# Layer 0 of a two-layer transformer: the query, key and value projection carried inside the attention stage

## What was changed

`phase_project` and its barrier are no longer called for layer 0. `phase_layer0` takes their place and that of `phase_attend0`. The projection of a batch is cut into eight steps: mean, variance, scaling, three products, the turning of the values, and a spare one, which in two batches carries one of the four products of W2 with the Hadamard matrix. Eleven slots run ahead of the first maxima: all of batch 0 but its spare one, and the first four of batch 1; two of the products of W2 follow them. After that group n carries slot n + 12, so that groups 0 to 51 carry the rest. Each step takes one bank of the ring of three, in its fixed order. TensorE issues the step behind the `values` of the second quarter of a group; VectorE reads the bank behind the group's 8th maximum and does its SBUF part behind the 12th; ScalarE has its part behind the first exponential of the third and of the fourth quarter; the second and third bfloat16 parts follow in the next group. The tiles of the projection are single or double now: `h` also holds the squares, and `swapped` the diagonal matrix.

```diff
-def phase_attend0(k, ins, qs, ks, vs, oscr):
+def phase_layer0(k, ins, qs, ks, vs, oscr):
...
+    MEAN, VAR, WIDE, PROD, TURN_V, SPARE = 0, 1, 2, 3, 6, 7
+    PRODS = DT + 1
+    PER = 8
+    AHEAD0 = 12
+    FIRST_SLOTS = [0, 1, 2, 3, 4, 5, 8, 6, 9, 10, 11]
...
+    def slot(n):
+        s = n + AHEAD0
+        return (s // PER, s % PER) if 0 <= s < PER * B else (0, None)
...
+    def step_of(b, step):
+        if step in (MEAN, VAR, WIDE, TURN_V):
+            return [(("mean", "var", "wide")[step] if step < PROD else "v", b)]
+        if step == SPARE:
+            return [("had", b + 1)] if b in (1, 2) else []
+        return [] if step is None else [("x", PRODS * b + step - PROD)]
...
+    ring = [entry for s in FIRST_SLOTS for entry in step_of(s // PER, s % PER)] + [("had", 0), ("had", 1)]
...
+            if m == 2 * L.R - 1:
+                ring += step_of(*slot(n))
...
+            read = {"top": s_top, "turned": s_turned, "mean": s_centred, "var": s_std, "wide": s_scaled,
+                    "x": s_free, "v": s_vpad, "had": s_w2h}[what]
+            pe.wait_ge(read, index + 1)
...
+                for n in range(NG):
+                    last_part(*slot(n - 1))
+                    if n % 4 == 0 and n // 4 > 0:
+                        prepare(n // 4 - 1)
+                    rest_of(*slot(n))
+                    if n + LAG < NG:
+                        chain(n + LAG)
...
+                def project(b, step)
...
+                    if step == VAR:
+                        pe.wait_ge(s_squared, b + 1)
+                    if step == WIDE:
+                        pe.wait_ge(s_diag, b + 1)
+                    if step == PROD:
+                        pe.wait_ge(s_h, b + 1)
+                    if step == TURN_V:
+                        pe.wait_ge(s_vT, b + 1)
+                    wait_bank(pe, entry[0])
+                    dst = bank(entry[0])
...
+                    elif step == VAR:
+                        for q in range(QT):
+                            for c in range(DT):
+                                mm = pe.matmul(dst[:, q:q + 1], h[:, c, q * P:(q + 1) * P], k.mean_of[:, 0:1],
+                                               start=(c == 0), stop=(c == DT - 1))
+                        mm.then_inc(s_var, 1)
...
+                    elif step == WIDE:
+                        pe.matmul(dst[:, :], ones[:, :], swapped[:, :], start=True, stop=True).then_inc(s_wide, 1)
...
+                    else:
+                        t = step - PROD
+                        for c in range(DT):
+                            lhs = wq[:, c, t * P:(t + 1) * P] if t < DT else wkv[:, c, :]
+                            mm = pe.matmul(dst[:, :], lhs, h[:, c, :], start=(c == 0), stop=(c == DT - 1))
+                        mm.then_inc(s_prod, 1)
...
+                        if kt == 1:
+                            project(*slot(n))
...
+                def norm_or_v(b, step):
+                    if step == MEAN:
+                        act.wait_ge(s_centred, b + 1)
+                        wait(act, s_prod, PRODS * b)
+                        act.activation(h[:, :, :], xc[:, :, :], ACT.Square).then_inc(s_squared, 1)
+                    if step == VAR:
+                        act.wait_ge(s_var, b + 1)
+                        act.activation(std[:, :], bank(("var", b))[:, 0:QT], ACT.Sqrt, bias=k.eps[:, 0:1]).then_inc(s_std, 1)
...
+                def first_part(b, step):
+                    if step in range(PROD, PROD + PRODS):
+                        m, r = PRODS * b + step - PROD, rows[step - PROD]
+                        act.wait_ge(s_rot, m + 1)
+                        if m >= 2:
+                            act.wait_ge(s_out[m % 2], stored(m - 2))
+                        act.copy(split[m % 2][0:r, 0, :], rot[m % 2][0:r, :]).then_inc(s_p1, 1)
...
+                            if kt == 0 and half == 0:
+                                second_part(*slot(n - 1))
...
+                            if kt == 2 and half == 0:
+                                norm_or_v(*slot(n))
+                            if kt == 3 and half == 0:
+                                first_part(*slot(n))
...
+                def of_bank(b, step):
+                    if step == MEAN:
+                        dve.wait_ge(s_mean, b + 1)
+                        wait(dve, s_h, b)
+                        mean2 = bank(("mean", b))[:, :].rearrange("p (o n) -> p o n", o=1).broadcast_to([P, DT, S])
+                        dve.tensor_tensor(xc[:, :, :], k.x[:, :, batch(b)], mean2, ALU.subtract).then_inc(s_centred, 1)
+                    if step == WIDE:
+                        dve.wait_ge(s_wide, b + 1)
+                        rstd2 = bank(("wide", b))[:, :].rearrange("p (o n) -> p o n", o=1).broadcast_to([P, DT, S])
+                        dve.tensor_tensor(xc[:, :, :], xc[:, :, :], rstd2, ALU.mult).then_inc(s_scaled, 1)
+                        dve.wait_ge(s_scaled, b + 1)
+                        for c in range(DT):
+                            last = dve.tensor_scalar(h[:, c, :], xc[:, c, :], k.mod_of(0, CA, c, b), k.mod_of(0, SA, c, b),
+                                                     ALU.mult, ALU.add)
+                        last.then_inc(s_h, 1)
...
+                        src = bank(("x", m))
+                        dve.wait_ge(s_prod, m + 1)
+                        wait(dve, s_rest, m - 1)
+                        wait(dve, s_rot, m)
+                        dve.stream_shuffle(swapped[0:r, :], src[0:r, :], HALF_TURN).then_inc(s_swap, 1)
+                        dve.tensor_tensor(rot[m % 2][0:r, :], src[0:r, :], cos[0:r, :], ALU.mult).then_inc(s_free, 1)
...
+                def of_rows(b, step):
+                    if step == VAR:
+                        dve.wait_ge(s_std, b + 1)
+                        dve.reciprocal(rstd[:, :], std[:, :]).then_inc(s_rstd, 1)
+                        dve.wait_ge(s_rstd, b + 1)
...
+                        dve.wait_ge(s_swap, m + 1)
+                        dve.tensor_tensor(swapped[0:r, :], swapped[0:r, :], sin[0:r, :], ALU.mult).then_inc(s_sin, 1)
+                        dve.wait_ge(s_free, m + 1)
+                        dve.wait_ge(s_sin, m + 1)
+                        dve.tensor_tensor(rot[m % 2][0:r, :], rot[m % 2][0:r, :], swapped[0:r, :], ALU.add).then_inc(s_rot, 1)
...
+                        if n + LAG < NG:
+                            maximum(n + LAG, m)
+                        if m == 2 * L.R - 1:
+                            of_bank(*slot(n))
+                        if m == 3 * L.R - 1:
+                            of_rows(*slot(n))
...
-            phase_project(k, L, ins, qs, ks, vs)
-            k.end_phase()
...
-                phase_attend0(k, ins, qs, ks, vs, oscr)
+                phase_layer0(k, ins, qs, ks, vs, oscr)
...
```

More of the change, by code:

```diff
@@ L736, in phase_attend0, with stored @@
     TU = UNITS // TILES
-    CLEARED = TILES * SLOTN + 3
-    ring = [("top", m) for m in range(UNITS)] + [("turned", 0)] + [("top", UNITS + m) for m in range(UNITS)]
+    CLEARED = TILES * SLOTN + 3 + 4
+    MEAN, VAR, WIDE, PROD, TURN_V, SPARE = 0, 1, 2, 3, 6, 7
[3 more added lines that the diff above has]
+    FIRST_SLOTS = [0, 1, 2, 3, 4, 5, 8, 6, 9, 10, 11]
+    rows = [P, P, KV]
+    REPEATS = [(0, 2, 3), (6, 1, 1)]
+    FIRST = [0, 3, 6, 7]
+    HALF_TURN = [i // L.HD * L.HD + (i + L.HD // 2) % L.HD for i in range(32)]
+    def slot(n):
+        s = n + AHEAD0
+        return (s // PER, s % PER) if 0 <= s < PER * B else (0, None)
+    def stored(m):
+        return 16 * sum(len(REPEATS) if i % PRODS < DT else PARTS for i in range(m % 2, m + 1, 2))
+    def step_of(b, step):
[5 more added lines that the diff above has]
+    ring = [entry for s in FIRST_SLOTS for entry in step_of(s // PER, s % PER)] + [("had", 0), ("had", 1)]
+    ring += [("top", m) for m in range(UNITS)] + [("turned", 0)] + [("top", UNITS + m) for m in range(UNITS)]
     for n in range(NG):
@@ L763, in phase_attend0 @@
         o = [sb(f"att0_o{w}", [P, S]) for w in range(2)]
+        wq, wkv, ones = sb("prj0_wq", [P, DT, D]), sb("prj0_wkv", [P, DT, 2 * KV]), sb("prj0_ones", [P, P])
+        cos, sin = sb("prj0_cos", [P, S]), sb("prj0_sin", [P, S])
+        h = sb("prj0_h", [P, DT, S])
+        xc = sb("prj0_centred", [P, DT, S])
+        std, rstd = sb("prj0_std", [P, QT]), sb("prj0_rstd", [P, QT])
+        swapped = sb("prj0_swapped", [P, S])
+        rot = [sb(f"prj0_rot{w}", [P, S]) for w in range(2)]
+        low = [sb(f"prj0_low{w}", [P, S]) for w in range(2)]
+        split = [sb(f"prj0_parts{w}", [P, PARTS, S], BF16) for w in range(2)]
+        vT, vpad = sb("prj0_vT", [P, S]), sb("prj0_vpad", [P, L.G, QT, VW])
         ps_s = [ps(f"att0_ps_s{n}", [P, HALF, S]) for n in range(2)]
@@ L775, in phase_attend0 @@
         s_w1, s_fly, s_high, s_low = (k.sem("att0_" + n) for n in ("w1_in", "fly", "w_high", "w_low"))
+        s_w, s_tables, s_w2, s_had, s_w2h = (k.sem("prj0_" + n) for n in (
```

(173 more changed lines are left out.)

43 lines of the change are left out of this document (32 added, 11 removed).

## The computation

```python
def _L0_attn_ref(x, Wq, Wk, Wv, Wo):        # x: 8 x 512 x 256 after the modulated layer norm
    H, KVH = (32, 8); D = E // H                 # 32 query heads, 8 key heads, D = 8
    Q = (x @ Wq.T).reshape(b, s, H, D)
    K = (x @ Wk.T).reshape(b, s, KVH, D)
    V = (x @ Wv.T).reshape(b, s, KVH, D)
    Q = _apply_rope(Q, cos, sin)
    K = _apply_rope(K, cos, sin)
    K = jnp.repeat(K, rep, axis=2)
    V = jnp.repeat(V, rep, axis=2)
    scores = jnp.einsum('bqhd,bkhd->bhqk', Q, K) / math.sqrt(D)
    probs = jax.nn.softmax(scores, axis=-1)
    out = jnp.einsum('bhqk,bkhd->bqhd', probs, V).reshape(b, s, H * D)
    return out @ Wo.T
```

## Baseline

| | us |
|---|---|
| median of 3 runs | 2710.67 |
| lowest and highest | 2706.02, 2747.99 |
| the profiled execution, its own time | 2709.85 |
| span of the profiled execution | 2708.0 |

### Its profile

How to read it: one execution, slowest core, us unless ns; L and a number is a source line. 1 busy time by engine, 2 the same in 40 slices (tenths; PEclk the granted TensorE clock), 3 DMA queues, 4 the chain that set the end, 5 groups by cost and what they waited for, 6 DMA issues and landing times. The chain is left out here.

```text
span 2708.0 us, 43742 instructions
## 1 busy us (share of the span) xinstructions
PE 2310.3 (85%) x16000; PEld 1491.2 (55%) x16000; DVE 1663.4 (61%) x2622; ACT 1205.3 (45%) x1731; POOL 865.4 (32%) x1226
## 2 busy tenths in 40 slices
PE   6758888888887799998995997878996999999952
PEld 4421221222121477775563765566775999999951
DVE  2768999999996533333763664553333666666634
ACT  1325888888887043442332333034542333333310
POOL 0441111111110022221443111006703666666556
PEclk9777999999999899999875999889997999999985
DMA  4452222222221200000233443430202222222124
GB/s 162 146 178 83 72 68 66 72 68 68 70 68 55 78 1 0 0 0 23 92 104 109 134 133 113 146 118 10 101 14 92 76 77 76 77 76 76 40 64 150
DMA packets 164917, 213.66 MB, mean 79 GB/s; under 512 B 24784, under 2 KB 123760, under 8 KB 161648
## 3 DMA queue, kind: packets, MB, share of 16 engines
q1 hardware_dynamic: 158576, 194.21, 22.1%
q0 software_dynamic: 6144, 16.79, 2.0%
HBM read 110.14 MB, written 99.61 MB: 77 GB/s over the span
## 5 line engine op out<-in xcount | busy, mean ns | idle before, releaser
L993 DVE TENSOR_REDUCE att_top<-att_ps_m 128x1 f32<-128x512 f32 x1024 | 635.6, 684 | 30.6 <-PE att_ps_m L903 29.5
L979 ACT ACTIVATE att_prob<-att_ps_s 128x1024 f32<-128x1024 f32 x512 | 502.9, 1024 | 94.1 <-PE att_ps_s L921 94.1
L903 PE MATMUL att_ps_m<-att_kx,att_qx 56*128 56x512 bf16 x1024 | 331.3, 393 | 87.4 <-DVE att_top L993 73.6
L921 PE MATMUL att_ps_s<-att_qx,att_kx 59*128 59x512 bf16 x1024 | 319.4, 387 | 2.1 <-ACT att_prob L979 1.8
L903 PEld LDWEIGHTS att_ps_m<-att_kx,att_qx 56*128 56x128 bf16 x1024 | 81.4, 93 | 421.8 <-DVE att_top L993 349.7
L2157 POOL TENSOR_TENSOR exp_hid_low<-exp_hid,exp_hid_high 128x256 fp32r<-128x256 f32 x320 | 245.5, 791 | 208.4 <-DVE exp_hid_high L2190 208.4
L933 PE MATMUL att_ps_o<-att_prob,att_v 128*32 128x512 f32 x2048 | 273.6, 606 | 0.8 <-ACT att_prob L979 0.5
L2190 DVE CAST exp_hid_high<-exp_hid 128x256 fp32r<-128x256 f32 x320 | 132.1, 424 | 135.5 <-ACT exp_hid L2120 133.8
L124 PE MATMUL exp_ps_h<-exp_x_low,exp_w_high 128*128 128x256 f32 x640 | 193.7, 303 | 2.8 <-POOL exp_w_low L2146 2.8
L2120 ACT ACTIVATE exp_hid<-exp_ps_h,exp_b 128x256 f32<-128x256 f32 x320 | 152.2, 476 | 87.7 <-PE exp_ps_h L126 80.2
L837 POOL TENSOR_TENSOR att_neg<-att_zero,att_top 128x16 f32<-128x16 f32 x64 | 14.2, 221 | 543.4 <-DVE att_top L993 543.4
(11 more groups left out here) (282 smaller groups left out, 5282.9 us busy)
## 6 DMA issues: line engine op xcount, KB each, us to landing
o_rows<-att_o SPq DMA_DIRECT2D x96, 256.0 KB, 2.2
exp_w<-in_exp_w SPq DMA_DIRECT2D x16, 1024.0 KB
att_qx<-q_parts SPq DMA_DIRECT2D x128, 112.0 KB
q_parts<-prj_parts SPq DMA_DIRECT2D x16, 768.0 KB, 3.6
att_qx<-q_parts SPq DMA_DIRECT2D x32, 384.0 KB
expert_rows<-row_zero SPq DMA_DIRECT2D x42, 256.0 KB, 3.0
exp_rows<-expert_rows SPq DMA_DIRECT2D x42, 256.0 KB
expert_out<-exp_y SPq DMA_DIRECT2D x40, 256.0 KB
```

Source lines behind the costliest of these rows:

```text
L903: pe.matmul(bank(step)[:, :], qx[u][lo:lo + DOT, jj, q * P:(q + 1) * P], kx[u][lo:lo + DOT, :], start=True, stop=True).then_inc(s_unit, 1)
L921: mm = pe.matmul(ps_s[half][:, j % HALF, :], kx[u][lo:lo + FULL, kt * P:(kt + 1) * P], qx[u][lo:lo + FULL, j // TILES, :], start=True, sto ...
L979: act.activation(prob[:, kt % 2, HALF * half:HALF * (half + 1), :], ps_s[half][:, :, :], ACT.Exp, scale=SCALE).then_inc(s_prob, 1)
L993: dve.tensor_reduce(top[n % 2][:, col:col + 1], bank(("top", UNITS * n + m))[:, :], AX.X, ALU.max).then_inc(s_top, 1)
```

## Timing with the edit

Run time went up by 3.8%.

| kernel | median us | lowest and highest | ratio to before, 95% interval |
|---|---|---|---|
| before (the 3 runs, and one beside the changed kernel) | 2727.65 | 2706.02, 2747.99 | |
| changed (4 runs) | 2818.74 | 2810.11, 2850.39 | 1.0382 [1.0241, 1.0524] |

The change makes the kernel slower by 3.8%. The runs of one kernel, before included, lie in two groups some 37 us apart, so the intervals are wide, and the ratios are taken over fast runs alone, so that they are not the quotients of the medians.

The account below looks back on a forecast made before the run. The prediction took VectorE to bound layer 0's attention and summed -121 us (early start) + 89 us (VectorE's work) + 45 us (waiting) = +13 us, giving 2724 us, between 2680 and 2765.

Parts of the forecast that it names:

- The early start: Layer 0 attention: maxima start near 85 us instead of 205.6 us, 121 us earlier, after about 33 us of first slots.
- VectorE's work in the groups: Layer 0 groups: VectorE keeps its projection work, some 13.5 us a batch; 89 us of 111 us go into the groups.
- the term for waiting: Layer 0 groups: waits for TensorE's steps and ScalarE's waits, together about 7 us a batch, 45 us over six and a half batches.
- ScalarE's waits: Layer 0 groups: waits for centred and rotated tiles, plus two 1.3 us table loads, within the 7 us a batch.
- the ring's part: Three banks hold at most about 1.9 us of maxima; waits 1.1 us a product, 2 variance, 1 mean and scaling.
- slow case: Layer 0 groups: if ScalarE's waits also hold up the scores, 12 us a batch are lost, about 2757 us.
- VectorE alone as the bound: Layer 0 attention is bound by VectorE, 606.3 of 623.0 us busy, with TensorE at 550 and ScalarE at 532 us.
- The rival that the ring of three banks: Follow-up runs' theory for the groups: 1.9 us float32 step behind the values, with three banks, is main cause; no chance given.

Follow-up runs that it names:

- both moves: Changed kernel with ScalarE's two projection pieces behind the second exponential of their quarter and TensorE's projection step two maxima earlier; median 2751.03 us, ratio 1.0201.

## Afterwards

### Why the prediction was wrong

The forecast was 2724 us, no measurable change; the kernel takes 2818.74 us, 3.8% more than before. The main cause is ScalarE's fixed order. Its pieces of the projection wait for VectorE or for a product of TensorE, in front of an exponential whose scores are ready; TensorE then cannot issue the next scores, the row maxima that are interleaved with them come late, and TensorE's granted clock falls. Moving these pieces behind the next exponential, with all work kept, cut a cycle of eight groups (one batch) from 116.0 to 105.7 us and the span from 2812.8 to 2747.8 us: 65.0 of the 104.8 us by which the change had lengthened it, 62%.

Point by point:

- **The early start was right.** Maxima at 85 us, 121 us earlier, were forecast; 86.27 us and 119.4 us were measured.
- **VectorE's work in the groups was right in kind and somewhat large.** Forecast were 13.5 us a batch, 89 us in all. Its busy time rises by 11.6 us a cycle of eight groups, over 6.5 cycles 75 us. Part of the gap is that the rotation's last sum took 0.69 us in the groups, where the old stage's mean was 1.09 us. With 4.2 us of this work left out, the cycle fell by 6.0 us: it is paid in full. (The 13.5 us were a slip, as 111 us over eight batches are 13.9 us; the sum used the 89 us.)
- **The step that failed is the term for waiting: 7 us a batch, 45 us in all.** It took ScalarE's waits as if they held up nothing. Measured is an idle VectorE of 24.8 us a cycle, against 1.55 us before: 23.3 us a cycle, 151 us over 6.5 cycles. With ScalarE's pieces placed later, 9.9 us of it went. With the 151 us for this term the sum is -119 + 75 + 151 = +107 us, and the spans differ by 104.8 us.
- **Within that term, the ring's part was sized nearly right.** This is the time in which VectorE runs out of maxima, three banks at most, while TensorE works on a projection step. Forecast were 1.1 us of waiting for a product, 2 for the variance, 1 each for mean and scaling, 7.3 us a batch. The trace has 1.6 us for each product and for the mean, 1.9 for the variance, 0.7 for the scaling, 9.0 us. Part of the gap is a misread row: the forecast took a step as two products of up to 0.83 us, but the row has two records for each product (64 for 32 products), and the step took 1.98 us.
- **ScalarE's waits were named and then priced at nothing.** All 7 us were already used up by the waits for TensorE's steps. In one cycle ScalarE waited 9.6 us for rotated tiles and 4.0 us for the centred one. The forecast's own slow case, 12 us a batch, put the right mechanism at half its size.
- **VectorE alone as the bound was wrong.** TensorE and ScalarE were busy for 88% and 85% of a group before. The group is a loop: maxima and scores interleaved on TensorE, exponentials, values, the next maxima. With ScalarE's pieces later, TensorE's step shortened by 0.85 us (half of each sum left out) made a product group 0.85 us shorter at the full granted clock, and VectorE's work shortened by 4.2 us a cycle took off 6.0 us. Both engines' added time counts in full, so neither is hidden under the other.
- **The rival that the ring of three banks and TensorE's step behind the values are the main cause is only in part tested.** ScalarE's move took 10.3 us off the cycle with ring and step as they were. Moving the step two maxima earlier alone saved 3.4 us a cycle, with the granted clock down from 0.91 to 0.86. Together with ScalarE's move it saved nothing more (105.77 against 105.71 us): it gained 2.4 us in five groups and lost 2.5 us in two, most of it in the variance group, where a bank now waits for ScalarE's root. Shortening the step helps; placing it elsewhere can help, if nothing behind it holds its bank. No run had a fourth bank.

TensorE's clock has a share in this. Before, the groups ran at a granted 1.00, which is 2.4 GHz. In the changed kernel the cycle has 0.91, and the drop to 1.2 GHz shows in the second product group right after TensorE's wait of 2.58 us for an exponential, where eight products took 1.93 us in place of 1.07; in the first product group the same wait was not followed by a drop. With ScalarE's pieces later the cycle has 0.97, and TensorE's busy time is 5.9 us less for the same work, an upper estimate of the clock's part in the 10.3 us. The mean group shows both parts: 15.89 us at a granted 0.89, 14.48 us with the same waits at 1.00 in another batch, 12.86 us at 1.00 with ScalarE's pieces later. So there the clock cost 1.4 us and ScalarE's order 1.6 us. In "What's actually happening" of its page "TensorE: Matmul & The Clock Gate", the Trainium skill says that the array's clock follows how busy the engine has recently been; the drop behind the wait in the second product group agrees.

What stays open: of the 15.0 us of idle VectorE a cycle that remain with ScalarE's pieces later, 9.0 us stand before VectorE's reading of a projection step or, for the variance, before the maxima right behind it, as in the changed kernel. No run separates the other 6 us, and none leaves out ScalarE's two table loads of 1.28 us in the variance group.

### What to carry to other kernels

Work that is moved into another stage's loop has to be priced on every in-order engine that it touches: ask what stands behind each new wait, not only how busy the engine is. Put a piece that waits for another engine behind the next ready piece of the loop, not in front of it, and check what that piece then holds longer: here the root held a bank. Where the engines of a loop hand work round at 85% to 98% busy, as here, take the added work of each as paid in full, and give the shortest measured loop time plus these sums as the optimistic case.

### What the runs showed of the hardware

- A float32 product with 512 columns took 1.98 us over 256 inputs and 1.13 us over 128 at the full granted clock, against 0.39 us recorded for one bfloat16 product of the same columns over 56 rows. The Trainium skill, in "TensorE Precision Notes" of the page "FP8 and Floating Point Precision", has float32 go through the array in four passes. The trace agrees roughly: the second 128 inputs add 0.85 us, and four times the 0.23 us that lie between the starts of back-to-back bfloat16 scores here are 0.92 us.
- The length of one wait did not decide TensorE's clock. A wait of 2.58 us was followed by the lower level in one product group (eight products in 1.93 us) and not in the one before it (1.06 us). With ScalarE's pieces moved later, waits of 1.6 us in the product groups were not followed by it (1.07 us), but two waits of 0.78 and 1.25 us in the scaling group were (1.94 us).
- A switch between the exponential and the root cost ScalarE one table load of 1.28 us. With both moves, an exponential ended at 391.20 us, the load ran from 391.22 to 392.50 us and the root began at 392.51 us.
